# Graph network, last stage in chunks of 500 nodes with ScalarE squares, after the second edge pass

### Which function is being tuned?

```python
# x1 = layernorm(x + first_layer(x)), 30000 x 128
feat = concatenate([x1[src], x1[dst]], axis=1)
h = relu(feat @ W1 + b1)
w = sigmoid(h @ W2 + b2)[:, 0]
agg = segment_sum(w[:, None] * x1[src], dst, num_segments=N)
att = x1 + agg
out1 = (att - mean(att)) * rsqrt(var(att) + 1e-5) * gamma + beta   # over a row
y = layernorm(x1 + out1)                                         # over a row
```

### What does the change do?

The last stage is written anew with chunks of 500 nodes (60 of them, four rows of 128 on 125 partitions), for the layout of the edge chunks. A loop `interleaved` can mix its steps with those of the edge pass; `node_steps` with DRAIN = 4 puts node chunk c at step 64 + c, behind the last edge chunk (59, whose latest stage is in step 62). TensorE multiplies the turned sums by a centering matrix (identity minus 1/128) instead of the identity, so the mean falls away (x1 has none), and ScalarE takes the sum of squares with Square and accum_out; rsqrt becomes Ln and Exp on ScalarE in both norms. One VectorE instruction a row multiplies by the inverse deviation and gamma. The second norm is computed as before, but its output is normalized on ScalarE alone. The lags are 0, 1 and 2 steps; x1 rows have three buffers, the row `ft` between the stages two, PSUM two banks.

To make room, the edge pass sums into three PSUM banks in turn instead of four (a bank holds 4, 2 or 1 tiles, for 1, 2 or 3 blocks), has two one-hot and window buffers instead of three, and the sigmoid becomes Exp on ScalarE with add and reciprocal on VectorE, so that ScalarE keeps one table of functions. A small test on the data at the start has two more steps.

```diff
+NODE_SLOTS = 3
+MID_SLOTS = 2
+LOAD_AHEAD = 3
-STORE_LAG = 8
+STORE_LAG = 4
-PAIRS = 4
+def node_steps(chunks):
+    at, steps = -1, {}
+    for c in range(chunks):
+        at = max(at + 1, chunks + DRAIN)
+        steps[at] = c
+    return steps
+def interleaved(chunks, nodes, *stages):
+    for s in range(min(0, min(nodes) - LOAD_AHEAD), max(nodes) + STORE_LAG + 1):
+        for of, lag, fn in stages:
+            k = s - lag if of == "edge" else nodes.get(s - lag, -1)
+            if 0 <= k < chunks:
+                fn(k, k % ESLOTS, k // ESLOTS)
...
 # TensorE, edge pass: sums (three banks; bank_place is held_place without its offset)
+                    bank, at, free = bank_place(k * TPC + t)
                     pe.wait_ge(picked, k * TPC + t + 1)
-                    if later(k, 1):
-                        pe.wait_ge(added, (k - 1) * TPC + t + 1)
-                    pe.matmul(banks[4 + t][:, 0:B * P], ...
+                    if at == 0 and free > 0:
+                        pe.wait_ge(added, free)
+                    pe.matmul(banks[SUM_BANK + bank][:, at:at + B * P], ...
...
 # TensorE, last stage
+            def attend(c, u, i):
+                pe.wait_ge(x1_loaded[u], loads_done(i))
+                if c >= 2:
+                    pe.wait_ge(n2["t"], c - 1)
+                bank = banks[ATT_BANK + c % 2]
+                pe.matmul(bank[0:ROWS, 0:TPC * D], ident[0:ROWS, 0:ROWS], fx[u]..., start=True, stop=False)
+                for j in range(TPC):
+                    mm = pe.matmul(bank[0:ROWS, j * D:(j + 1) * D], node_table[:, ...], center[:, :], start=False, stop=(j == TPC - 1))
+                mm.then_inc(n2["att"], 1)
...
 # ScalarE
-                act.activation(gate1[0:ROWS, u, :], banks[3][0:ROWS, 0:TPC], ACT.Sigmoid, bias=b2_col[0:ROWS, :])
+                act.activation(gate1[0:ROWS, u, :], banks[2][0:ROWS, CHUNK:CHUNK + TPC], ACT.Exp, bias=nb2_col[0:ROWS, :], scale=-1.0)
+            def squares(c, u, i):
+                act.wait_ge(n2["att"], c + 1)
+                if c >= NODE_SLOTS:
+                    act.wait_ge(n2["rsA"], c - NODE_SLOTS + 1)
+                if c >= MID_SLOTS:
+                    act.wait_ge(n2["out"], c - MID_SLOTS + 1)
+                for j in range(TPC):
+                    last = act.activation(ft[c % MID_SLOTS][:, j, :], banks[ATT_BANK + c % 2][0:ROWS, j * D:(j + 1) * D], ACT.Square, accum_out=ssqA[:, u, j:j + 1])
+                last.then_inc(n2["squared"], 1)
+            def inverse_a(c, u, i):
+                act.wait_ge(n2["squared"], c + 1)
+                act.activation(rsA1[:, u, :], ssqA[:, u, :], ACT.Ln, bias=eps_sum[:, :]).then_inc(n2["logA"], 1)
+                act.wait_ge(n2["logA"], c + 1)
+                act.activation(rsA1[:, u, :], rsA1[:, u, :], ACT.Exp, scale=-0.5).then_inc(n2["rsA"], 1)
+            def inverse_b(c, u, i):
+                act.wait_ge(n2["mvB"], c + 1)
+                act.activation(rsB[:, u, :], mvB[:, u, :, 1:2]..., ACT.Ln, bias=eps_row[:, :]).then_inc(n2["logB"], 1)
+                act.wait_ge(n2["logB"], c + 1)
+                act.activation(rsB[:, u, :], rsB[:, u, :], ACT.Exp, scale=-0.5).then_inc(n2["rsB"], 1)
+            def norm_out(c, u, i):
+                act.wait_ge(n2["mbB"], c + 1)
+                for j in range(TPC):
+                    last = act.activation(fo[u][:, j, :], ft[c % MID_SLOTS][:, j, :], ACT.Identity, bias=mbB[:, u, j:j + 1], scale=rsB[:, u, j:j + 1])
+                last.then_inc(n2["out"], 1)
+                    interleaved(EC, NODES_NARROW, ("edge", 2, relu_rows), ("node", 2, inverse_b), ("edge", 1, copy_in(L1, xsT1, xdT1, L1["product"], True)),
+                                ("edge", 2, sigmoid_rows), ("node", 2, norm_out), ("node", 0, squares), ("node", 0, inverse_a))
...
 # VectorE
+            def scale_gamma(c, u, i):
+                dve.wait_ge(n2["rsA"], c + 1)
+                if c >= MID_SLOTS:
+                    dve.wait_ge(n2["out"], c - MID_SLOTS + 1)
+                for j in range(TPC):
+                    last = dve.scalar_tensor_tensor(out=ft[c % MID_SLOTS][:, j, :], in0=banks[ATT_BANK + c % 2][0:ROWS, j * D:(j + 1) * D],
+                                                    scalar=rsA1[:, u, j:j + 1], in1=g1_row[:, :], op0=ALU.mult, op1=ALU.mult)
+                last.then_inc(n2["t"], 1)
+            # add_xb, stats_b, moments_b: as before on ft, four rows
+            def shift_b(c, u, i):
+                dve.wait_ge(n2["rsB"], c + 1)
+                dve.scalar_tensor_tensor(out=mbB[:, u, :], in0=mvB[:, u, :, 0:1]..., scalar=-1.0, in1=rsB[:, u, :], op0=ALU.mult, op1=ALU.mult).then_inc(n2["mbB"], 1)
+                    interleaved(EC, NODES_NARROW, ("edge", 0, make_onehot(L1)), ("node", 1, scale_gamma), ("node", 2, shift_b), ("edge", 2, add_one), ("node", 1, add_xb),
+                                ("edge", 2, invert), ("node", 1, stats_b), ("edge", 2, pick_rows), ("node", 1, moments_b), ("edge", 3, add_sums))
```

More of the change, by code:

```diff
@@ L20 @@
+import math
 from contextlib import ExitStack
@@ L57 @@
 ROW_SLOTS = 6
-ROW_SLOTS0 = 4
+ROW_SLOTS0 = 3
 MAP_SLOTS0 = 2
 HELD_BANKS = 3
+SUM_BANK = 3
+ATT_BANK = 6
+MAP_SLOTS1 = 2
+DRAIN = 4
 TWO_BLOCKS_FROM = 22
@@ L107, in blocks, with released, bank_place @@
     return 1 + (k >= TWO_BLOCKS_FROM) + (k >= THREE_BLOCKS_FROM)
-def held_place(tile):
+def released(c, chunks):
+    return min(chunks, 1 + math.ceil(math.sqrt(chunks * (c + 1))))
+def node_steps(chunks):
[10 more added lines that the diff above has]
+                fn(k, k % ESLOTS, k // ESLOTS)
+def bank_place(tile):
     per_bank = lambda t: 4 // blocks(t // TPC)
@@ L118, in held_place @@
     free = starts[group - HELD_BANKS + 1] if group >= HELD_BANKS else 0
-    return 8 - HELD_BANKS + group % HELD_BANKS, (tile - starts[-1]) * blocks(tile // TPC) * P, free
+    return group % HELD_BANKS, (tile - starts[-1]) * blocks(tile // TPC) * P, free
 def loads_done(i):
@@ L138, in gnn_two_layers @@
     assert PER_PART == HALVES * ROWS and WINDOW <= 512
+    NODES_NARROW, NODES_WIDE = node_steps(EC), {c: c for c in range(EC)}
     assert HALVES * ROWS * 2 == CHUNK and NCH % NSLOTS == 0 and PER_PART * NPART == N
@@ L172, in node_cols @@
             return node_table[:, bass.ds(c * NC + at, n)]
-        ARENA = 19568
+        ARENA = 19232
         arena = sb("arena", [P, ARENA])
@@ L260, in gnn_two_layers @@
         xsT1, xdT1, hid1 = V1[0:3]
[L261 to L264, removed]
+        V1 = V1[3:]
+        onehot1 = V1[0:MAP_SLOTS1]
+        V1 = V1[MAP_SLOTS1:]
+        rel_t1 = [v.bitcast(REL) for v in V1[0:ESLOTS]]
+        window1 = V1[ESLOTS:ESLOTS + MAP_SLOTS1]
+        pick1 = [v[0:ROWS] for v in V1[ESLOTS + MAP_SLOTS1:ESLOTS + MAP_SLOTS1 + PICKS]]
         gate1 = sb("gate1", [P, ESLOTS, TPC])
@@ L342, in gnn_two_layers @@
         rows_stored = sems("rows_stored", NSLOTS)
-        n2 = {s: sem("n2_" + s) for s in ("xb", "t", "t_rest", "s", "stA", "mvA", "sdA", "rsA", "mbA", "normA", "stB", "mvB", "sdB", "rsB", "mbB", "normB", "normB_rest")}
+        x1_loaded, out_stored = sems("x1_loaded", NODE_SLOTS), sems("out_stored", NODE_SLOTS)
+        n2 = {s: sem("n2_" + s) for s in ("xb", "att", "squared", "logA", "rsA", "logB", "t", "s", "stB", "mvB", "rsB", "mbB", "out")}
+        center_ready = sem("center_ready")
+        gate_step = sem("gate_step")
         @block.sync
@@ L452, in _, with x1_load, out_store @@
                 sp.wait_ge(rows_stored[u], 16 * (NCH // NSLOTS))
+            def x1_load(c, u, i):
+                if c >= NODE_SLOTS:
+                    sp.wait_ge(n2["att"], c - NODE_SLOTS + 1)
+                    sp.wait_ge(n2["xb"], c - NODE_SLOTS + 1)
+                sp.dma_start(fx[u], x1_dram[c * CHUNK:(c + 1) * CHUNK, :].rearrange("(j p) f -> p j f", p=ROWS)).then_inc(x1_loaded[u], 16)
+            def out_store(c, u, i):
+                sp.wait_ge(n2["out"], c + 1)
+                sp.dma_start(out[c * CHUNK:(c + 1) * CHUNK, :].rearrange("(j p) f -> p j f", p=ROWS), fo[u]).then_inc(out_stored[u], 16)
             def l1_loads(narrow):
                 if narrow:
-                    straight(EC, ESLOTS, (0, map_load(L1)))
+                    interleaved(EC, NODES_NARROW, ("edge", 0, map_load(L1)), ("node", -LOAD_AHEAD, x1_load), ("node", STORE_LAG, out_store))
                 else:
@@ L459, in l1_loads @@
                     wide_sums(L1, agg_dram, 1)
+                    interleaved(EC, NODES_WIDE, ("node", -LOAD_AHEAD, x1_load), ("node", STORE_LAG, out_store))
             by_width(sp, l1_loads)
[L463 to L474, removed]
+            for u in range(NODE_SLOTS):
+                sp.wait_ge(out_stored[u], 16 * (EC // NODE_SLOTS))
         @block.gpsimd
@@ L568, in _, with add_beta, gather1 @@
                 pool.wait_ge(rows_stored[u], 16 * (NCH // NSLOTS))
+            def add_beta(c, u, i):
+                pool.wait_ge(x1_loaded[u], loads_done(i))
+                if c >= NODE_SLOTS:
```

(105 more changed lines are left out.)

104 lines of the change are left out of this document (63 added, 41 removed).

### What does the profiler show before the change?

One profiled execution on the slowest core, in us unless ns is written; L12 is line 12 of the kernel. 1 busy time (PEld: TensorE's weight loads), 2 busy tenths in 40 slices (PEclk: granted clock), 3 DMA queues, 4 the chain that ended last, 5 costly groups with the idle time before them and its releaser, 6 DMA issues. The chain is left out here.

```text
span 1559.7 us, 24004 instructions
## 1 busy us (share of the span) xinstructions
PE 1036.3 (66%) x5378; PEld 767.1 (49%) x5378; DVE 1274.6 (82%) x3713; ACT 925.9 (59%) x2037; POOL 921.7 (59%) x693
## 2 busy tenths in 40 slices
PE   3667678888888820233332888899999986656661
PEld 2444456666656510122221566688887754434441
DVE  2999999999999869899997344566667659999998
ACT  8777777777777720488885333333322216777777
POOL 5887777677766000354443778788786416566653
PEclk9898998998999965555555899999999998788776
DMA  4443354444544147465655444555555502444443
GB/s 103 102 104 93 100 129 121 114 128 128 137 134 135 51 135 214 103 155 149 154 148 142 122 108 104 143 145 144 144 165 151 156 18 69 119 114 112 114 119 92
DMA packets 266387, 191.88 MB, mean 123 GB/s; under 512 B 44664, under 2 KB 252649, under 8 KB 266249
## 3 DMA queue, kind: packets, MB, share of 16 engines
q1 hardware_dynamic: 227849, 159.08, 38.1%
q0 software_dynamic: 38400, 31.28, 8.4%
HBM read 158.84 MB, written 30.90 MB: 122 GB/s over the span
## 5 line engine op out<-in xcount | busy, mean ns | idle before, releaser
L521 POOL DMA_INDIRECT arena<-in_x,idx_all x240 | 360.6, 1503 | 140.1 <-issue 76.4
L521 POOL DMA_INDIRECT arena<-x_scratch,idx_all x240 | 294.6, 1227 | 102.0 <-issue 83.1
L623 PE MATMUL psum<-arena 128*128 128x125 f32 x1776 | 220.7, 277 | 0.2 <-DMA arena<-in_x 0.2
L564 POOL TENSOR_TENSOR arena<-arena 128x600 f32<-128x600 f32 x50 | 72.4, 1449 | 236.5 <-ACT arena L900 236.5
L623 PEld LDWEIGHTS psum<-arena 128*128 128x128 f32 x1776 | 210.4, 194 | 0.8 <-issue 0.8
L681 PE MATMUL psum<-arena 125*128 125x256 f32 (+2 forms) x480 | 134.7, 427 | 112.5 <-ACT arena L811 97.6
L715 PE MATMUL psum<-ident,arena 128*120 128x128 f32 x250 | 66.1, 430 | 214.6 <-POOL arena L564 214.6
L1217 DVE TENSOR_SCALAR arena<-iota_f,rel_col,gate 125x256 f32<-125x256 f32 (+2 forms) x240 | 95.1, 462 | 133.6 <-ACT gate L937 128.7
L715 PEld LDWEIGHTS psum<-ident,arena 128*120 128x120 f32 x250 | 45.8, 213 | 235.1 <-POOL arena L564 213.2
L681 PEld LDWEIGHTS psum<-arena 125*128 125x128 f32 x480 | 85.5, 213 | 145.3 <-ACT arena L811 107.2
L932 ACT ACTIVATE arena<-psum,cols 128x500 f32<-128x500 f32 x60 | 40.6, 677 | 187.1 <-PE psum L737 187.1
(11 more groups left out here) (119 smaller groups left out, 2654.3 us busy)
## 6 DMA issues: line engine op xcount, KB each, us to landing
arena<-rel_scratch SPq DMA_DIRECT2D x120, 125.0 KB, 3.5
arena<-in_node_vec SPq DMA_DIRECT2D x50, 300.0 KB, 3.5
arena<-in_x SPq DMA_DIRECT2D x50, 300.0 KB, 4.0
x_scratch<-arena SPq DMA_DIRECT2D x50, 300.0 KB, 3.2
arena<-x_scratch SPq DMA_DIRECT2D x50, 300.0 KB, 3.9
out<-arena SPq DMA_DIRECT2D x50, 300.0 KB, 3.1
arena<-in_x SPq DMA_DIRECT2D x100, 128.0 KB
arena<-x_scratch SPq DMA_DIRECT2D x100, 128.0 KB
```

Of the source, the lines that this page charges most:

```text
L521: pool.indirect_dma_start(out=rows[u][0:ROWS, t, :], out_offset=None, in_=table, in_offset=bass.IndirectOffsetOnAxis(ap=idx_all[0:ROWS, k, ...
L623: mm = pe.matmul(banks[1][:, t * ROWS:(t + 1) * ROWS], L["windows"][v][:, (t * B + w) * D:(t * B + w + 1) * D], L["onehots"][v][:, at:at + ...
```

### What were the times without the change?

| what | value |
|---|---|
| time, median of 3 runs (range) | 1560.93 us (1558.89 to 1561.94) |
| profiled execution: its own time, its span | 1562.33 us, 1559.7 us |
| busy over the span: PE, DVE, ACT, POOL | 66%, 82%, 59%, 59% |
| second edge pass, stretch 1100 to 1200 us: PE, DVE, ACT busy | 100.00, 66.04, 28.88 us |
| last add of the edge pass into node_table ends | 1274.5 us |
| last stage, stretch 1400 to 1500 us: PE, DVE, ACT, POOL busy | 61.89, 99.90, 71.72, 61.04 us |
| the same stretch: granted TensorE clock, share of DMA | 0.81, 0.47 |

### What was expected?

VectorE's work in the last stage and TensorE's chain in the edge pass were taken to bound the kernel. 1561 + 127 (loop) + 18 (edge pass) - 3 (table loads) = about 1703 us; predicted 1700 us, 80% between 1650 and 1750.

### Did it help?

The edit cost 3.6% of the run time.

The changed kernel took 1617.02 us (median of 4 runs, 1612.07 to 1620.23), the kernel before 1561.2 us beside it: a ratio of 1.036, with a 95% interval of 1.033 to 1.039. That is 56 us slower. The forecast was slower too, but by 139 us, to 1700 us with 1650 to 1750 as its range.

What follows compares the result with a forecast made beforehand.

Steps and rivals of the forecast that it cites:

- The edge pass: Edge pass at three blocks a window: the fourth sum waits for its own chunk's first add, +18 us.
- 13 chunks at 1.5 us: Edge pass: thirteen chunks with three blocks a window, each about 1.5 us longer, put at +18 us.
- Fewer table loads: ScalarE's loads of function tables: fewer of them were to give back 3 us.
- The loop: Last stage: ScalarE and VectorE wait for each other in every step, 6.0 to 7.7 us, most likely 6.7; +127 us.
- VectorE's leg: VectorE's part of a last-stage step: one shift of 0.60 us and four scalings of 1.3 to 2.4 us.
- the small instruction: VectorE's shift in the last stage, priced at 0.60 us, also used as upper bound for each of the four scalings.
- ScalarE's leg: ScalarE's part of a last-stage step: output 4 x 0.41, squares 4 x 0.37, inverse 2 x 0.31, 3.74 us.
- handing over: Passing work between ScalarE and VectorE in a last-stage step, about 0.4 us.
- filling and draining: Start and end of the last stage, which bring its sixty steps from 402 us to 412.
- The rival: Last stage: the loop is hidden, VectorE's 4.2 us a chunk sets about 265 us, 1540 us in all; faster 0.05.

### Why the prediction had the right sign and the wrong size

The prediction was that the time rises by 139 us, to 1700 us, for two reasons: a loop through ScalarE and VectorE in the last stage (+127 us), and a longer edge pass (+18 us, less 3 us for table loads). Measured were +56 us.

**The main cause.** The last stage takes 60 steps of 5.21 us where the kernel before took 50 of 5.38 us; from the last add of the edge pass to the end that is 320.1 us instead of 285.2, +35 us. The edge pass ahead of it ends 18 us later. VectorE's work did go down, from busy all the time (179.90 of 180 us) to 107.47 of 180 us. It gained nothing, because two other limits took over, both above what the engines need: a loop through ScalarE and VectorE, and the transfers of 125 partitions, each of which holds a step at 4.72 us, while stores issued late added another 0.5 us. With the order of ScalarE's stages changed so that the squares come ahead of the output norm of the chunk two back (and a third buffer for the row between them; this opens the loop), and each transfer cut into 120 and 5 partitions, a step took 3.56 us and the kernel 1514 us, 3% less than before the change. Either edit alone left 4.72 us a step and 1583 to 1589 us.

**The edge pass: right.** It ended 18.2 us later, where 18 were forecast (the forecast's own 13 chunks at 1.5 us would have been 19.5). With three blocks a window the fourth sum of a chunk needs the bank of the first, so it waits until VectorE has made its picks and the first add. From the first add of the first such chunk to the end of the pass it is 114.0 us instead of 94.5. Eleven steps are longer by 1.54 us for that wait (9.79 us instead of 8.25 in the steady ones), 17 us together. With four banks for the sums the pass ended at 1274.4 us instead of 1292.7, though the new gate steps stayed. Two things that the forecast didn't have make up the other 2.5 us, so that the size was met in part by luck. One chunk's four picks took 2.57 us instead of 1.83, beside a GpSimd add of the last stage that ran from 1265.08 to 1266.35 us. In the next step TensorE's granted clock was 0.66 (1268 to 1273 us, a mean over both its levels, against 1.00 before and behind), after a wait of 2.11 us for the first add, and its two dense products took 3.69 us instead of 2.00. Against that, these chunks began 1.3 us earlier.

**Fewer table loads: too much.** The forecast gave 3 us back for them. Two loads of 1.28 us are gone, but the first add of the edge pass came only 0.7 us earlier, and the second load had run at 1266.50 us, 8 us before the last add of the pass. At most 1.3 us of it can be seen.

**The loop: right in kind.** Output norm, squares, inverse, then VectorE's scaling, then the shift on which the next output norm hangs: with no DMA wait left (transfers in pieces of 120 and 5), these follow each other directly and make 4.72 us a step (4.74 in the one that is split up below).

**The size of the loop: wrong, and this is the step that failed.** The forecast was 6.7 us a step, and 6.0 at the least. VectorE's leg was set at 0.6 us for the shift and 1.3 to 2.4 us for the four scalings; it is 1.23 us in all, from the start of a scaling to the start of the output norm. The four scalings take 1.13 us, less than the lower bound of 4 x 0.33, as they start 0.26 us apart. The 0.6 us for the small instruction was half of the 1.21 us that a row of the timeline gives for two; the group's mean is 602 ns as well. In the kernel before its median is 154 ns and its maximum 1216 ns, as the view of that line says:

```profile
L1172 DVE SCALAR_TENSOR_TENSOR arena<-arena x150: 127/154/1216, 655.3 to 1553.6; 120x5 f32<-120x5 f32 x150
```

and the timeline of the kernel before shows what the long ones have in common:

```profile
1420.22 2.12 POOL L584 TENSOR_TENSOR arena<-arena,be_row 120x640 f32<-120x640 f32 x1
1421.22 1.21 DVE L1172 SCALAR_TENSOR_TENSOR arena<-arena 120x5 f32<-120x5 f32 x2
```

The first of the two starts inside a GpSimd instruction of 2.12 us and lasts until that one ends; the second is short. In the changed kernel no GpSimd work falls beside the shift, and all 60 took 148 to 161 ns. Read so, 0.6 us was a wait for another engine, written down as the price of an instruction, and as a bound on the four scalings it was wrong once more. The Trainium skill, page SBUF — State Buffer, section "SBUF: two separate sides", says that a VectorE instruction with two SBUF inputs and a GpSimd instruction that reads SBUF share a pair of ports under an exclusive lock, which the one that starts first holds for its whole length. The trace agrees, with 1.21 us for two shifts beside GpSimd and 0.15 us for one alone. No run took the GpSimd instruction away from beside the shift, so the cause of those long shifts rests on the two traces.

ScalarE's leg was set at 3.74 us, or up to 4.3 us, plus 0.4 us for handing over. It is 3.51 us with the handing over: a Square with its accumulator read takes 0.25 us of the engine's time from start to start, as the read runs alongside the next Square, where I had put the 0.37 us of a normalization from PSUM and up to 0.15 more. Together the loop was sized at 6.7 us instead of 4.72, 119 us over 60 steps.

**The transfers: missed.** Nothing in the forecast allowed for stores and loads of 125 partitions to be slower than those of 120. A store of 250 KB takes 6.6 to 8.4 us to land where 300 KB took 3.1 us. It was issued two steps after its data were ready, with three buffers, and on SyncE's queue it stood behind a load that waited for TensorE (127.0 us of such waits from 1300 to 1500 us). So the output norm waited 59.7 us for buffers, and the step was 5.21 us instead of 4.72. To issue the store two steps earlier took this wait away, and so did pieces of 120 and 5 partitions. TensorE's part of the chain that led to a late store was 2.98 to 3.76 us at a granted clock of 0.73 (1320 to 1500 us); no run changed the clock alone, so its share of the wait stays open.

With the loop opened as well, 125 partitions at a time held the step at 4.72 us and 107 GB/s, and 120 and 5 let it fall to 3.56 us and 142 GB/s, while pieces of 115 and 10 held it at 4.57 us. It is the number of partitions that counts, not the number of pieces. The records of single packets say the same (1320 to 1500 us). With the loop opened and 125 partitions, some packet was under way all the time, and 5 to 7 of them at once in 95% of it. In the kernel before, with 120 partitions, none was under way in 42% of the time, and 14 at once at the median of the rest; with pieces of 120 and 5 it was none in 32%, and 14 as well. The Trainium skill, page DMA: Bandwidth & Descriptors, section "Why a DMA increments its semaphore by 16 and not by 1", has the rule: a transfer runs on the largest number of DMA engines, at most 16, that divides the slowest dimension of both its sides. By it 125 and 115 partitions go over 5 engines and 120 over 15, and the busiest engine of pieces of 115 and 10 has 24/25 of its former load: 4.72 x 24 / 25 = 4.53 us, an estimate beside 4.57 measured. The traces don't name the engine of a packet, so the count of 5 is not shown as such. The rule fits the steps of the three runs with the loop opened, and roughly the packets under way.

**The sum.** The errors had opposite signs: 119 us too much for the loop, 29 us too little for the DMA wait (60 x 0.49), and 2 us too much for filling and draining, so the last stage came out 92 us too long in the forecast. The edge pass with the table loads came out 3 us too short. That the time moved the way that was forecast is no proof of the whole sum: with the transfers cut in two the loop alone left the last stage at 290.0 us, 5 us above the 285.2 before, where the forecast had it 127 us above.

**The rival** in which VectorE's 4.2 us a chunk sets the stage and the time ends at 1540 us did not happen. It also priced VectorE too high: VectorE is busy 3.1 us a chunk in the changed kernel (107.47 of 180 us, at 5.21 us a step). With both limits out of the way ScalarE sets the stage (175.16 of 180 us busy), and the kernel took 1514 us.

### What carries over to other kernels?

When an engine's work is moved away, follow one item through the stages in their program order: a loop through two engines is found on paper, and its step is the sum of its legs, however idle both engines look. Take the price of an instruction from the median and the minimum, not from the mean, and look in the timeline at what runs beside the long ones. When a chunk's shape changes, compare what its transfers take to land before and after. Here 120 partitions moved well, 125 and 115 did not, and to cut off the last 5 as a transfer of their own was enough. Look too at what stands ahead of a store in the queue that issues it.

### What did the runs show of the hardware that was not expected?

- Transfers of 250 KB over 125 partitions in rows of 512 bytes: 6.6 to 8.4 us to land, and 107 GB/s for loads and stores together where they were the limit; over 120 partitions 3.1 us for 300 KB, and 142 GB/s with pieces of 120 and 5, where they were not the limit.
- A VectorE instruction on 4 or 5 elements a partition takes 0.15 us, and up to 1.2 us beside a GpSimd instruction of 2.1 us.
- An issue of such a load on SyncE took 0.26 us at the median in the changed kernel, and 2.30 us where the transfers were the limit.
- Four Squares of 125x128 from PSUM, each with an accumulator read (278 and 207 ns), start 0.25 us apart.
